# Folding the first layer norm of a graph kernel past its second weight matrix

**Profile.** How to read it: one execution, slowest core, us unless ns; L and a number is a source line. 1 busy time by engine, 2 the same in 40 slices (tenths; PEclk the granted TensorE clock), 3 DMA queues, 4 the chain that set the end, 5 groups by cost and what they waited for, 6 DMA issues and landing times.

```text
span 876.7 us, 13234 instructions
## 1 busy us (share of the span) xinstructions
PE 742.1 (85%) x4730; PEld 664.3 (76%) x4730; DVE 754.1 (86%) x1572; ACT 365.0 (42%) x718; POOL 355.5 (41%) x246
## 2 busy tenths in 40 slices
PE   7897889798897988889788896988979888896974
PEld 6786779687686977779677795977869777795863
DVE  6898988989989798898989889798898989888556
ACT  4636334263443526425263433535435263342421
POOL 5362632717345252542717336163442616326001
PEclk9999979999997998989998898999999899899897
DMA  8122020020201102020020201202020020000001
GB/s 260 37 97 96 25 96 1 24 98 24 96 0 58 62 24 96 0 112 7 24 96 24 96 0 33 87 24 96 0 89 31 24 96 25 0 1 24 1 1 48
DMA packets 16728, 44.53 MB, mean 51 GB/s; under 512 B 4544, under 2 KB 5440, under 8 KB 14784
## 3 DMA queue, kind: packets, MB, share of 16 engines
q1 hardware_dynamic: 16704, 44.21, 13.8%
HBM read 35.82 MB, written 8.39 MB: 50 GB/s over the span
## 4 chain that ended last, share of the span: by engine, by line
PE 45%; DVE 37%; issue 11%; POOL 4%; ACT 2%; DMA 1%; DVEq 0%; POOLq 0%; ACTq 0%; SPq 0%
PE bank L490 11%; PE bank L471 10%; DVE shift L817 7%; PE bank L454 5%; PE bank L440 5%; DVE H_bf L769 5%; DVE stats L803 5%; DVE wide L762 4%; DVE y L916 4%; POOL rstd L1099 3%; PE bank L405 3%; PE bank L480 3%; PE bank L431 2%; DVE y L867 2%; PE bank L445 2%
## 5 line engine op out<-in xcount | busy, mean ns | idle before, releaser
L1096 POOL TENSOR_TENSOR varp<-moments,eps_col 128x4 f32<-128x4 f32 x48 | 9.8, 204 | 316.9 <-DVE moments L811 316.9
L1128 POOL TENSOR_TENSOR adj_masked<-adj_raw,maskrow 128x512 f32<-128x512 f32 x64 | 135.6, 2150 | 3.7 <-DMA maskrow<-in_nodemask_dram 3.7
L405 PE MATMUL bank<-wide,HT 128*128 128x256 f32 x512 | 88.2, 348 | 57.8 <-DVE wide L762 57.8
L405 PEld LDWEIGHTS bank<-wide,HT 128*128 128x128 f32 x512 | 85.1, 258 | 64.3 <-DVE wide L762 64.2
L1113 POOL TENSOR_TENSOR gy<-y,gy 128x512 fp32r<-128x512 f32 x30 | 53.1, 1769 | 183.3 <-ACT gy L653 183.3
L649 ACT ACTIVATE z<-z 128x512 f32<-128x512 f32 x64 | 38.4, 624 | 162.8 <-DVE z L937 162.8
L490 PE MATMUL bank<-W2T_hi,wide 128*128 128x256 f32 x512 | 99.5, 286 | 0.5 <-DVE wide L756 0.5
L420 PE MATMUL bank<-W1T_hi,gy 128*128 128x512 f32 x256 | 83.1, 395 | 0.6 <-DVE gy L756 0.6
L490 PEld LDWEIGHTS bank<-W2T_hi,wide 128*128 128x128 f32 x512 | 81.1, 188 | 2.9 <-issue 1.1
L817 DVE SCALAR_TENSOR_TENSOR shift<-moments,rstd 128x4 f32<-128x4 f32 x48 | 59.9, 1248 | 18.8 <-POOL rstd L1099 17.3
L490 PE MATMUL bank<-W2T_lo,wide 128*128 128x256 f32 x256 | 71.9, 281 | 0.0
(11 more groups left out here) (128 smaller groups left out, 1957.4 us busy)
## 6 DMA issues: line engine op xcount, KB each, us to landing
adj_raw<-in_adj_dram SPq DMA_DIRECT2D x15, 1024.0 KB, 4.8
x_raw<-in_x_dram SPq DMA_DIRECT2D x16, 512.0 KB, 5.6
out_dram<-result SPq DMA_DIRECT2D x16, 512.0 KB, 2.6
row<-in_adj_dram SPq DMA_DIRECT2D x16, 256.0 KB, 5.9
maskrow<-in_nodemask_dram SPq DMA_DIRECT2D x16, 256.0 KB, 5.9
adj_raw<-in_adj_dram SPq DMA_DIRECT2D x4, 256.0 KB, 5.7
z<-in_L_gnn_W_dram SPq DMA_DIRECT2D x1, 512.0 KB, 8.7
v<-in_L_gnn_W_dram SPq DMA_DIRECT2D x1, 512.0 KB, 9.7
```

The lines of the kernel that those rows point to most:

```text
L405: last = pe.matmul(bank[6 + c // 2][:, cols(c % 2, D)], HT[q][:, e, cols(c)], halves_of(part)[:, e, :], start=(e == 0 and part is m2_hi), ...
L1128: pool.tensor_tensor(adj_masked[q][:, c, :].rearrange("p (k n) -> p k n", k=NB), adj_raw[q][:, c, :].rearrange("p (n k) -> p k n", k=NB), ...
```

**Old kernel.**

| | before |
|---|---|
| median of three runs (lowest, highest) | 879.5 us (879.47, 884.64) |
| span of the profiled execution | 876.7 us |
| TensorE (PE): busy, share | 742.1 us, 85% |
| VectorE (DVE): busy, share | 754.1 us, 86% |
| ScalarE (ACT): busy, share | 365.0 us, 42% |
| GpSimd (POOL): busy, share | 355.5 us, 41% |
| chain that ended last, by engine | PE 45%, DVE 37%, issue 11%, POOL 4% |
| mean granted TensorE clock | 0.924 of full speed |

**Task.**

```python
def hypergraph_conv(x, adj, W, b):
    H = (adj != 0).astype(x.dtype)
    w = adj.reshape(N, -1)[:, :C]
    xw = jnp.einsum('ncd,hd->nch', x, W)
    Dn = jnp.einsum('nce,ne->nc', H, w)      # then inverted where positive
    Be = H.sum(axis=1)                       # then inverted where positive
    m = Be[:, :, None] * jnp.einsum('nce,nch->neh', H, xw)
    out = Dn[:, :, None] * jnp.einsum('nce,neh->nch', H, m)
    return out + b

def layer_norm(x, g, b):
    mu = jnp.mean(x, axis=-1, keepdims=True)
    var = jnp.var(x, axis=-1, keepdims=True)
    return (x - mu) * jax.lax.rsqrt(var + EPS_LN) * g + b

h = jax.nn.relu(hypergraph_conv(x, adj, W1, b1))
h = layer_norm(h, gamma, beta)
y = hypergraph_conv(h, adj, W2, b2)
return y + x
```

**Modification.** z is no longer normalised. Its rows are transposed right behind relu. In the set-up W2 (times gamma) is centred: the sum of its rows over the 512 hidden features, divided by 512, is taken off each of them, so that a product with it is free of the mean of the row it is applied to. y1 is multiplied by rstd, one number for each row, as it leaves PSUM, and W2 beta is added in the same operation.

```diff
 # TensorE
+            def column_sums_of_W2():
+                pe.wait_ge(ones_ready, 1)
+                pe.wait_ge(W2g_ready, HB)
+                for k in range(HB):
+                    last = pe.matmul(bank[6][:, 0:D], ones[:, :], W2c[:, k, :], start=(k == 0), stop=(k == HB - 1))
+                last.then_inc(W2mean_filled, 1)
...
                 if not tail:
                     set_up_products()
+                    column_sums_of_W2()
...
-                pe.wait_ge(n1_ready, i + 1)
-                pe.wait_ge(n1_end_ready, i + 1)
-                if not tail:
-                    pe.wait_ge(W2T_lo_ready, 2)
+                pe.wait_ge(relu_ready, NB * i + NB)
+                if not tail:
+                    pe.wait_ge(W2T_lo_ready, 1)
                 elif prepare:
                     pe.wait_ge(HT_ready, NB * i + 2 * NB)
-                transpose_n1(i)
+                transpose_r(i)
 # ScalarE, set-up
             for h in range(2):
                 act.wait_ge(W2T_filled, h + 1)
-                for k in range(2 * h, 2 * h + 2):
-                    act.activation(W2T_hi[:, k, :], bank[6 + h][:, cols(k % 2, D)], ACT.Identity,
-                                   scale=gamma_col[:, k:k + 1], bias=0.0)
                 act.activation(W2T_f[:, 2 * h:2 * h + 2, :], halves(bank[6 + h][:, :]), ACT.Copy).then_inc(W2T_f_ready, 1)
+            for k in range(HB):
+                act.activation(W2c[:, k, :], bank[6 + k // 2][:, cols(k % 2, D)], ACT.Identity,
+                               scale=gamma_col[:, k:k + 1], bias=0.0).then_inc(W2g_ready, 1)
 # ScalarE, each step
-                act.wait_ge(shift_ready[0], i + 1)
-                normalise(0, z, z, (0, 1)).then_inc(n1_ready, 1)
                 if tail:
                     make_v(i, 1)
                 else:
                     x_high(0, 1, 0)
+                    act.wait_ge(W2c_ready, HB)
+                    act.activation(W2T_hi[:, :, :], W2c, ACT.Copy).then_inc(W2T_hi_ready, 1)
 # VectorE
-            for h in range(2):
-                dve.wait_ge(W2T_f_ready, h + 1)
-                for k in range(2 * h, 2 * h + 2):
-                    last = dve.scalar_tensor_tensor(W2T_lo[:, k, :], bank[6 + h][:, cols(k % 2, D)],
-                                                    gamma_col[:, k:k + 1], W2T_hi[:, k, :].bitcast(F32),
-                                                    ALU.mult, ALU.subtract)
-                last.then_inc(W2T_lo_ready, 1)
+            def centre_W2():
+                dve.wait_ge(W2mean_filled, 1)
+                for k in range(HB):
+                    dve.scalar_tensor_tensor(W2c[:, k, :], bank[6][:, 0:D], -1.0 / HID, W2c[:, k, :],
+                                             ALU.mult, ALU.add).then_inc(W2c_ready, 1)
...
             def make_y1(i, h):
                 dve.wait_ge(y1_filled, 2 * i + h + 1)
-                dve.tensor_tensor(y1[:, h, :], bank[6 + h][:, :], w2beta[:, :, :].rearrange("p a d -> p (a d)"),
-                                  ALU.add).then_inc(y1_ready, 1)
+                for c in range(2 * h, 2 * h + 2):
+                    last = dve.scalar_tensor_tensor(y1[:, h, cols(c % 2, D)], bank[6 + h][:, cols(c % 2, D)],
+                                                    rstd[0][:, c:c + 1], w2beta[:, :], ALU.mult, ALU.add)
+                last.then_inc(y1_ready, 1)
...
                 else:
                     dve.wait_ge(adj_in[1], 16)
                     make_H_bf(1, range(NB))
-                take_shift(0, i)
-                dve.wait_ge(shift_ready[0], i + 1)
-                normalise_end(0, z, z).then_inc(n1_end_ready, 1)
+                    centre_W2()
...
+                if not tail:
+                    lo_of(W2T_lo[:, :, :], W2c, W2T_hi[:, :, :], W2T_hi_ready, 1, W2T_lo_ready)
-                for k, frm in enumerate(n1T_bank):
-                    lo_of(n1T_lo[:, k, :], bank[frm][:, :], n1T_hi[:, k, :], n1T_hi_ready, HB * i + k + 1, n1T_lo_ready)
+                for k, frm in enumerate(rT_bank):
+                    lo_of(rT_lo[:, k, :], bank[frm][:, :], rT_hi[:, k, :], rT_hi_ready, HB * i + k + 1, rT_lo_ready)
...
+                dve.wait_ge(rstd_ready[0], i + 1)
                 make_y1(i, 0)
```

More of the change, by code:

```diff
@@ L66, in graph_kernel @@
         S_bank = (0, 1, 4, 5)
-        n1T_bank = (6, 7, 2, 3)
+        rT_bank = (6, 7, 2, 3)
         adj_raw = [sb(f"adj_raw{q}", [P, NB, N]) for q in range(2)]
@@ L90, in graph_kernel @@
         m2_hi, m2_lo = wide[:, 1, 0:2, :], wide[:, 1, 2:4, :]
-        n1T_hi, n1T_lo = wide[:, 0], wide[:, 1]
+        rT_hi, rT_lo = wide[:, 0], wide[:, 1]
         gy = sb("gy", [P, 2, 2, BANK], F32R)
@@ L126, in graph_kernel @@
         Wv_hi, Wv_lo = sb("Wv_hi", [P, DB, D], F32R), sb("Wv_lo", [P, DB, D], F32R)
-        w2beta = sb("w2beta", [P, 2, D])
+        w2beta = sb("w2beta", [P, D])
         W1_in = z[:, 0:2, :].rearrange("p a n -> p (a n)").rearrange("p (k d) -> p k d", d=D)
@@ L131, in graph_kernel @@
         W2_in = v[:, :, :]
+        W2c = v[:, :, :].rearrange("p a n -> p (a n)").rearrange("p (k d) -> p k d", d=D)
         Wv_in = result[:, 0:2, :]
@@ L148, in graph_kernel @@
         y2_filled, z_filled, x1T_filled = sem("y2_filled"), sem("z_filled"), sem("x1T_filled")
-        xmT_filled, v_filled, n1T_filled = sem("xmT_filled"), sem("v_filled"), sem("n1T_filled")
+        xmT_filled, v_filled, rT_filled = sem("xmT_filled"), sem("v_filled"), sem("rT_filled")
         S_filled, y1_filled, w_filled, p_filled = sem("S_filled"), sem("y1_filled"), sem("w_filled"), sem("p_filled")
@@ L155, in graph_kernel @@
         x1T_hi_ready, xmT_hi_ready, v_ready = sem("x1T_hi_ready"), sem("xmT_hi_ready"), sem("v_ready")
-        n1_ready, n1T_hi_ready, exp_ready = sem("n1_ready"), sem("n1T_hi_ready"), sem("exp_ready")
+        rT_hi_ready, exp_ready = sem("rT_hi_ready"), sem("exp_ready")
         y1_hi_ready, result_ready = sem("y1_hi_ready"), sem("result_ready")
@@ L162, in graph_kernel @@
         y2_ready, z_ready, x1T_lo_ready = sem("y2_ready"), sem("z_ready"), sem("x1T_lo_ready")
-        xmT_lo_ready, n1T_lo_ready, scored = sem("xmT_lo_ready"), sem("n1T_lo_ready"), sem("scored")
+        xmT_lo_ready, rT_lo_ready, scored = sem("xmT_lo_ready"), sem("rT_lo_ready"), sem("scored")
         w_ready, y1_ready, bias_ready = sem("w_ready"), sem("y1_ready"), sem("bias_ready")
@@ L166, in graph_kernel @@
         p_ready, y3_ready = sem("p_ready"), sem("y3_ready")
-        x1_end_ready, n1_end_ready, result_end_ready = sem("x1_end_ready"), sem("n1_end_ready"), sem("result_end_ready")
+        x1_end_ready, result_end_ready = sem("x1_end_ready"), sem("result_end_ready")
         max_ready, degree_ready = sem("max_ready"), sem("degree_ready")
@@ L186, in graph_kernel @@
         W1T_lo_ready, W2T_lo_ready = sem("W1T_lo_ready"), sem("W2T_lo_ready")
+        W2g_ready, W2mean_filled, W2c_ready, W2T_hi_ready = sem("W2g_ready"), sem("W2mean_filled"), sem("W2c_ready"), sem("W2T_hi_ready")
         M_lo_ready, Wv_lo_ready = sem("M_lo_ready"), sem("Wv_lo_ready")
@@ L474, in make_S, with transpose_r @@
                     last.then_inc(S_filled, 1)
-            def transpose_n1(i):
-                for k, to in enumerate(n1T_bank):
+            def transpose_r(i):
+                for k, to in enumerate(rT_bank):
                     for c in range(NB):
                         last = pe.transpose(bank[to][:, cols(c)], z[:, c, cols(k)], ident[:, :])
-                    last.then_inc(n1T_filled, 1)
+                    last.then_inc(rT_filled, 1)
             def make_y1(i, c, blocks=range(HB)):
@@ L486, in make_y1 @@
                     if c == 0:
-                        pe.wait_ge(n1T_hi_ready, HB * i + k + 1)
-                        pe.wait_ge(n1T_lo_ready, HB * i + k + 1)
-                    for s, w in ((n1T_hi, W2T_hi), (n1T_hi, W2T_lo), (n1T_lo, W2T_hi)):
+                        pe.wait_ge(rT_hi_ready, HB * i + k + 1)
+                        pe.wait_ge(rT_lo_ready, HB * i + k + 1)
+                    for s, w in ((rT_hi, W2T_hi), (rT_hi, W2T_lo), (rT_lo, W2T_hi)):
                         last = pe.matmul(bank[6 + c // 2][:, cols(c % 2, D)], s[:, k, cols(c)], w[:, k, :],
-                                         start=(k == 0 and s is n1T_hi and w is W2T_hi),
-                                         stop=(k == HB - 1 and s is n1T_lo))
+                                         start=(k == 0 and s is rT_hi and w is W2T_hi),
+                                         stop=(k == HB - 1 and s is rT_lo))
                 if c % 2 and HB - 1 in blocks:
@@ L635, in split_products @@
                 act.wait_ge(w2beta_filled, 1)
-                act.activation(w2beta[:, 0, :], bank[1][:, 0:D], ACT.Copy)
-                act.activation(w2beta[:, 1, :], bank[1][:, 0:D], ACT.Copy).then_inc(w2beta_ready, 1)
+                act.activation(w2beta[:, :], bank[1][:, 0:D], ACT.Copy).then_inc(w2beta_ready, 1)
                 act.wait_ge(Wv_loaded, 16)
@@ L716, in step @@
```

(17 more changed lines are left out.)

**Effect.** Change in run time: +1.6%.

The changed kernel takes 894.42 us (median of four runs, 892.79 to 896.54) against 880.14 us for the kernel before (879.47 to 884.64, four runs): a ratio of 1.0163 with a 95% interval of 1.013 to 1.0195, so 14.3 us slower. The forecast was 884.5 us, 8 times in 10 between 877 and 889.5 us; the measured time lies above that range.

What follows compares the result with a forecast made beforehand. The prediction took TensorE to set the pace where the change acts, and summed 879.5 us + 2 us for the y1 pairs + 3 us for the first graph's set-up = 884.5 us, 8 times in 10 between 877 and 889.5 us.

Steps and rivals of the forecast that it cites:

- TensorE sets the pace where z is normalised: Middle graphs: TensorE runs without a gap, so removing VectorE's 1.00 us and ScalarE's 1.52 us normalising passes counts for nothing.
- Two operations for one addition: Second half of y1, each graph: two 128x256 operations take 0.80 us against 0.69 us, about 2 us over 16 graphs.
- A net delay of 2 to 4 us, once, in the first graph: First graph: transposes wait for W2's centring, rounding and remainder, less the old remainder; 2 to 4 us, once.
- The strongest way to the slower side: y1 pair beside GpSimd at 0.68 us an operation: 0.67 us more per graph, 894 us; slower by over 1%, chance 0.13.

**Why the prediction was wrong.**

The main cause of the 14.3 us is twofold, and the two halves are about equal. First, the new set-up of W2 stands in front of the first graph's transposes: put into the kernel before by itself it costs 0.63% (0.38 to 0.88), 5.5 us, and it makes the first graph come through the pipeline 7.7 us later in a pair of traces in which GpSimd was held back at the start of either kernel, so that a collision there is in neither. Second, y1 is made by two VectorE operations per half, at a place where VectorE is the chain: with one operation in their place (and the multiplication by rstd left out) the changed kernel falls from 894.42 to 887.36 us, and the changed step without the new set-up costs 0.68% (0.42 to 0.93), 6.0 us. The sum of the prediction had 3 us for the first and 2 us for the second; both terms failed.

- **TensorE sets the pace where z is normalised, so the passes taken away count for nothing: right.** The transposes had no idle time before them in the middle graphs, before and after. VectorE's freed time became a wait for the products for S: 7.1 us of idle time in the run before, 35.6 us after.
- **Two operations for one addition cost 0.11 us a graph, about 2 us: the right mechanism, mis-sized, 7.0 us.** The 0.80 us for such a pair came from a row of the chain of waits, which leaves out the part of the pair that overlaps the operation before it; the timeline has 0.86 us for the same pair. The y1 pair takes 0.88 us where the single addition took 0.69 us, 0.19 us more. But from the first graph to the last the kernel loses 7.0 us over 15 graphs, about 0.47 us each, and 0.5 us in all is left when y1 is one operation. The part beyond 0.2 us a graph was not in the sum at all; by the traces it is TensorE's clock, which is granted at 2.4 GHz, its full speed, or at 1.2 GHz. Every fourth graph of the kernel before has a mean of 0.97 of full speed and takes 51.7 us, the others have 0.90 to 0.94 and take 53.3 us on average. With the pair the graphs at 0.97 are gone, and all take 53.5 us on average. That the pair is the cause is shown by the run with one operation; the share of the clock, some two thirds, is read from the traces, and no run isolates it.
- **A net delay of 2 to 4 us, once, in the first graph: failed, by the path.** The centring, the rounding and the remainder were added up and the old remainder taken off, but VectorE's list was not read in order. Two degree sums, which belong to the next graph and do not need W2, stand between the centring and the remainder. They used to run while ScalarE normalised and GpSimd waited. With the centring ahead of them they come later, and GpSimd comes earlier: ScalarE, which no longer normalises, rounds the next x at once (34.4 instead of 35.4 us, although the profiled graph itself ran 3.4 us late), so GpSimd goes straight from rstd to its work on x. The sums run beside it and take 2.35 and 2.81 us instead of 0.68 each. With these sums moved behind the remainders the kernel took 890.0 us, 4.4 us less, and the transposes began 3.5 us earlier. Of the 6.8 us by which the transposes begin later in the pair of traces without the collision, that leaves an estimated 3.3 us for the parts that were added up, together with TensorE's column sums (1.74 us on the chain), which the sum left out: without the degree sums the term would have been about right, in part by luck, since the remainder, put at up to 2.7 us, took 1.2 us.
- **The strongest way to the slower side, y1 beside GpSimd at 0.68 us an operation, 894 us: the time came out by luck, the way did not.** The y1 operations averaged 0.48 us and were not held up; they read one operand from PSUM. The 0.68 us was a quarter of 2.71 us, in which three operations of 0.47 to 0.48 us and one of 1.52 us ran. What ran beside GpSimd and was held was the degree sums, which read two operands from SBUF.

The Trainium skill's page "SBUF — State Buffer", in the section "SBUF: two separate sides", says that VectorE and GpSimd share one pair of ports as an exclusive lock, taken for a whole instruction by whichever starts first, and that a VectorE operation with two SBUF inputs is among those that need it, against a GpSimd operation that reads SBUF. The trace agrees: the two sums ended 0.56 and 0.55 us behind the GpSimd operations that ran beside them, and the y1 pair, with one input in PSUM, took its 0.88 us.

What is not settled: how the 5.5 us of the set-up alone by its times and the 7.7 us by the traces fit together beyond the width of the intervals; why the collision at the start stands in every trace with the new set-up that lacks the wait, and whether it comes and goes from run to run; and why 0.2 us more in each graph takes away the graphs with the higher clock.

**What to carry to other kernels.**

Removing work from an engine that waits in that stretch buys nothing; look for what the change puts where that engine is the chain, and count it at the distance between starts in the trace, not at one row of the chain. When a one-time set-up is moved behind the first piece of work, read the in-order list of each engine for what stands between its parts, and ask which other engine is set free earlier and will run beside it. A small delay in a chain that makes TensorE wait can cost more than its size, as here 0.47 us for 0.2 us; compare the granted clock graph by graph before calling it small.

**What was not expected of the hardware.**

A degree sum of 128x512 with both operands in SBUF takes 0.68 us in most places, and in the first graph of the changed kernel 2.35 or 2.81 us beside a GpSimd operation that was there first, until just behind that operation's end. In a middle graph it is GpSimd that takes longer: two sums ran at 423.13 and 423.74 us in 0.67 and 0.68 us, and the GpSimd operation that came up at 423.38 us, between their starts, took 2.18 us, against 1.39 us for its like right behind it. The y1 pair, with an operand in PSUM, took the same 0.88 us inside that GpSimd operation (at 424.55 us; it ran from 423.38 to 425.56 us) as with GpSimd idle (at 421.76 us).

The clock granted to TensorE differed from graph to graph in a pattern that repeated: 0.90, 0.91, 0.94 and 0.97 of full speed in the kernel before, 0.90, 0.91 and 0.94 with 0.2 us more on VectorE in each graph, and that came with a loss of 0.47 us a graph.
